# A fused attention and expert layer on eight cores: another sequence of loads and engine work, larger batches of the product with V

## What was changed

- The product with V is done in batches of 8 key tiles (phases with 8), 8 and 8 (phases with 16), and 8, 4, 4 in the last, where there were batches of 4 and 8 before: 13 batches in place of 21.
- The first chunk of turned inputs is loaded ahead of the weights; the queries' load goes from ScalarE's queue into SyncE's; the angle tables come ahead of the second key chunk; the nine expert loads are spread over the phases as 4, 0, 1, 0, 1, 2, 1, 0, 0, where there were 4 and then one behind each of the first five transfers of maxima.
- The 10 transposes of the identity ahead of the first work on the inputs are gone (the 2 ahead of the first projection stay).
- All four lists are in another sequence. Some evacuations of PSUM may now be done by either engine (rows, attention turned, hidden), the low parts of the keys by GpSimd or VectorE, and the engine of a copy follows from the list in which it stands. The memset of V's column of ones comes earlier on GpSimd.

The core of the diff; of the lists only the heads are shown:

```diff
-SPIN = {("dev", 1): 10, ("K", 0): 2}
+SPIN = {("K", 0): 2}
...
-CUTS = {KEYS[0]: (4, 8), KEYS[1]: (4, 8, 16)}
-LAST_CUTS = (4, 8, 12, 16)
+CUTS = {KEYS[0]: (8,), KEYS[1]: (8, 16)}
+LAST_CUTS = (8, 12, 16)
...
-SUM_DVE = 3
 NLOAD = 9
-FIRST_LOADS = 4
+LOADS = (4, 0, 1, 0, 1, 2, 1, 0, 0)
...
+dev:1@6 center@0 K:0@6 K:1@0 dev:2@1 K:2@6 V:1@2 rows:0,0@1 rows:0,1@3 rows:0,2@0 rows:0,3@4 dev:3@5 dev:4@0 rows:1,0@4 rows:1,1@5 rows:1,2@1
+rows:1,3@6 max:0@4 max:1@5 max:2@3 rows:2,0@1 rows:2,1@4 rows:2,2@6 max:3@1 max:4@5 max:5@3 V:2@4 max:6@6 max:7@1 K:3@5 max:8@6 max:9@0 K:4@2 V:3@1
+max:10@6 V:4@3 max:11@4 max:12@0 max:13@1 max:14@6 max:15@5 rows:2,3@4 scores:0@0 scores:1@3 scores:2@4 scores:3@1 scores:4@0 scores:5@6 rows:3,0@3
+scores:6@4 scores:7@5 max:16@1 max:17@0 rows:3,1@3 max:18@6 scores:8@1 max:19@4 scores:9@5 scores:10@0 max:20@3 max:21@6 scores:11@1 scores:12@2
+max:22@5 scores:13@4 max:23@0 scores:14@3 scores:15@1 av:0 max:24@6 max:25@2 rows:3,2@0 max:26@3 rows:3,3@4 max:27@6 max:28@5 max:29@0 out:0@1
+max:30@2 rows:4,0@3 av:1 scores:16@6 max:31@0 scores:17@3 max:32@4 scores:18@2 scores:19@1 max:33@6 max:34@5 scores:20@0 rows:4,1@3 scores:21@2
+scores:22@4 scores:23@1 max:35@6 max:36@0 max:37@2 scores:24@5 scores:25@1 rows:4,2@4 max:38@6 scores:26@3 max:39@0 out:1@5 av:2 scores:27@6 max:40@1
...
+dev:1 center hi:0 dev:2 hi:1 dev:3 rows:0,0 hi:2 rows:0,1 rows:1,2 rows:1,3 rows:2,0 rows:2,1 rows:2,2 V:1 dev:4 V:2 V:3 V:4 hi:3 rows:2,3 exp:0 exp:1
...
+stats:0 var:1 rope:0 sum:0 rope:1 sum:1 var:2 rows:0,2 rows:0,3 rope:2 sum:2 rows:1,0 rows:1,1 lo:2 max:0 max:1 var:3 max:2 max:3 max:4 max:5 max:6
+whole:0,0 max:7 whole:0,1 max:8 whole:0,2 var:4 mt:0 rope:3 max:9 max:10 max:11 max:12 whole:1,0 whole:1,1 whole:1,2 mt:1 max:13 max:14 max:15 rope:4
...
+rstd:0 pad scale:0 rstd:1 scale:1 lo:0 rstd:2 scale:2 lo:1 queries:0 queries:1 rstd:3 scale:3 queries:2 rstd:4 scale:4 sum:3 lo:3 causal:0 causal:1
+causal:2 causal:3 queries:3 sum:4 causal:4 causal:5 causal:6 causal:7 causal:8 causal:9 causal:10 queries:4 causal:11 lo:4 causal:12 causal:13
...
+EITHER = ("copy", "sum", "lo", "x2l")
+ON = {task: engine for engine in ORDER for task in ORDER[engine] if task[0] in EITHER}
+COPY_ON = [[ON["copy", a, b] for b in range(OVER)] for a in range(NA)]
...
+        def made(engine, kind, n):
+
+            on = ON[kind, n]
+            engine.wait_ge(s[f"{kind}_{on}"], sum(ON[kind, m] == on for m in range(n + 1)))
+
+        def low_part(n):
+
+            w = TILES[n]
+            at = 1 if n == 0 else 2
+            b = pre(n).rearrange("p t h r -> p (t h) r")
+            return b[:, :, at * DK:(at + 1) * DK], roped[:, n % 2, 0:w * P].rearrange("p (th d) -> p th d", d=DK), b[:, :, 0:DK].bitcast(F32)
 
...
+            load_turned(1)
             sp.dma_start(one[:, 0:O_WO], one_in[:, 0:O_WO]).then_inc(s["w_in"], 16)
-            load_turned(1)
+            sp.dma_start(xq[:], xq_in).then_inc(s["xq_in"], 16)
             load_turned(0)
-            load_turned(2)
             sp.dma_start(two[:, 0:T_MASK], two_in[:, 0:T_MASK]).then_inc(s["tab_in"], 16)
-            for n in range(3, NCH):
+            for n in range(2, NCH):
                 load_turned(n)
             sp.dma_start(two[:, T_MASK:], two_in[:, T_MASK:]).then_inc(s["two_in"], 16)
             sp.dma_start(one[:, O_WO:], one_in[:, O_WO:]).then_inc(s["wo_in"], 16)
             sp.dma_start(three[:], three_in).then_inc(s["three_in"], 16)
-            for k in range(FIRST_LOADS):
-                load_experts(k)
-            for f in range(len(PHASES)):
-                max_to_queries(f)
-                if FIRST_LOADS + f < NLOAD:
-                    load_experts(FIRST_LOADS + f)
+            for f, n in enumerate(LOADS):
+                if f:
+                    max_to_queries(f - 1)
+                for k in range(sum(LOADS[:f]), sum(LOADS[:f]) + n):
+                    load_experts(k)
...
-            act.dma_start(xq[:], xq_in).then_inc(s["xq_in"], 16)
...
+            def low(n):
+
+                dve.wait_ge(s["hi_act"], n + 1)
+                dve.tensor_tensor(*low_part(n), ALU.subtract).then_inc(s["lo_dve"], 1)
...
+            def evacuate_rows(n, g):
+                written(dve, "rows", n, g)
+                dst = qT[:, g] if n == 0 else kst[:, g, (n - 1) * CW:n * CW]
+                dve.tensor_copy(dst, bank("rows", n, g)[:, 0:TILES[n] * P]).then_inc(read_sem("rows", n, g), 1)
+
+            def attention_turned(a):
+                written(dve, "aT", a)
+                dve.tensor_copy(attnT[:, a * P:(a + 1) * P], bank("aT", a)[:, 0:P]).then_inc(read_sem("aT", a), 1)
```

More of the change, by code:

```diff
@@ L119 @@
 LAST_KEYS = [START[NG + 1 + ((b + 1) * WSIZE - 1) // S] - 1 for b in range(OVER)]
-COPY_ON = (["dve"] * 6 + ["pool"] * 10, ["act"] * 6 + ["dve"] * 6 + ["pool"] * 4)
-SIDE = dict(x2T=("act", "act"), rpT=("dve", "act"), wT=("dve", "act"), overw=("dve", "act"), gather=("dve", "act"), turned=("dve", "act"),
-            Y=("dve", "act"))
 def reads_of(task):
@@ L130 @@
 PE_ORDER = """
[L131 to L150, removed]
@@ new lines @@
+scores:22@4 scores:23@1 max:35@6 max:36@0 max:37@2 scores:24@5 scores:25@1 rows:4,2@4 max:38@6 scores:26@3 max:39@0 out:1@5 av:2 scores:27@6 max:40@1
+max:41@2 scores:28@3 max:42@4 scores:29@0 scores:30@6 scores:31@5 rows:4,3@1 out:2@3 max:43@0 max:44@6 max:45@2 av:3 max:46@0 scores:32@6 out:3@4
+scores:33@5 max:47@2 max:48@1 scores:34@3 scores:35@0 max:49@6 scores:36@2 aT:0@4 max:50@5 max:51@3 scores:37@1 y:0@4 scores:38@0 max:52@2 scores:39@6
+scores:40@4 scores:41@1 scores:42@5 max:53@0 av:4 scores:43@6 x2T:0@1 scores:44@2 scores:45@3 max:54@4 max:55@5 max:56@0 scores:46@6 max:57@1
@@ new lines @@
+scores:47@2 sgate:0@4 max:58@6 max:59@0 max:60@5 av:5 scores:48@6 scores:49@0 scores:50@1 max:61@2 scores:51@3 lg:0@5 max:62@6 max:63@4 scores:52@0
+scores:53@2 scores:54@1 max:64@5 scores:55@6 max:65@3 max:66@4 sup:0@0 scores:56@1 max:67@5 scores:57@6 scores:58@2 av:6 max:68@6 count:0@4 rank:0@0
+scores:59@1 out:4@5 max:69@2 scores:60@3 scores:61@6 max:70@4 scores:62@0 scores:63@1 max:71@5 max:72@3 scores:64@6 scores:65@0 max:73@1 scores:66@2
+av:7 scores:67@6 max:74@0 out:5@2 scores:68@3 gather:0,0@4 max:75@6 max:76@1 scores:69@5 scores:70@0 before:0@2 scores:71@3 max:77@4 scores:72@6
@@ new lines @@
+scores:73@5 max:78@1 max:79@0 scores:74@2 gu:0,0@3 gu:0,1@6 av:8 scores:75@0 number:0@1 rpT:0@2 part:6@3 scores:76@6 scores:77@0 hT:0,0@1 scores:78@4
+scores:79@3 gather:0,1@5 scores:80@6 scores:81@0 scores:82@2 scores:83@3 scores:84@4 scores:85@5 scores:86@6 scores:87@1 scores:88@0 gu:0,2@2 av:9
+gu:0,3@3 scores:89@6 scores:90@1 wT:0@2 scores:91@4 turned:0,0@0 scores:92@6 scores:93@2 over:0@5 hT:0,1@1 scores:94@4 scores:95@0 out:6@6 av:10 av:11
+av:12 down:0,0@6 down:0,1@2 hT:0,2@0 out:7@1 gather:0,2@3 overw:0@6 aT:1@2 hT:0,3@0 part:0@1 y:1@6 gu:0,4@0 down:0,2@6 gu:0,5@1 down:0,3@2 x2T:1@0
@@ new lines @@
+turned:0,1@3 hT:0,4@4 lg:1@0 part:1@5 turned:0,2@6 sgate:1@3 rank:1@0 count:1@6 hT:0,5@1 sup:1@2 part:2@6 gather:1,0@0 part:3@4 before:1@1 down:0,4@6
+down:0,5@0 gu:1,0@3 gather:1,1@6 rpT:1@1 part:4@2 number:1@3 hT:1,0@4 gu:1,1@6 gu:1,2@3 gu:1,3@4 down:1,0@5 hT:1,1@6 wT:1@0 turned:1,0@1 over:1@2
+sdown turned:1,1@3 part:5@2 hT:1,2@5 gather:1,2@0 hT:1,3@6 overw:1@1 combine:0 down:1,1@0 gu:1,4@4 gu:1,5@6 down:1,2@1 down:1,3@4 combine:1
+turned:1,2@5 hT:1,4@6 hT:1,5@0 combine:2 combine:3 down:1,4@6 down:1,5@0 combine:4 combine:5
@@ L154 @@
 """
 ACT_ORDER = """
[L156 to L163, removed]
@@ L164 @@
-copy:1,4 tanh:1,2 copy:1,5 Y:1,0 wT:1 tanh:1,3 overw:1 gather:1,2 turned:1,1 tanh:1,4 Y:1,1 tanh:1,5 Y:1,2 Y:1,3 turned:1,2 Y:1,4 Y:1,5
+dev:1 center hi:0 dev:2 hi:1 dev:3 rows:0,0 hi:2 rows:0,1 rows:1,2 rows:1,3 rows:2,0 rows:2,1 rows:2,2 V:1 dev:4 V:2 V:3 V:4 hi:3 rows:2,3 exp:0 exp:1
+exp:2 exp:3 exp:4 rows:3,0 exp:5 exp:6 exp:7 rows:3,1 exp:8 exp:9 exp:10 exp:11 exp:12 exp:13 hi:4 exp:14 sums:0 rows:3,2 exp:15 rows:3,3 rows:4,0
+exp:16 exp:17 exp:18 exp:19 exp:20 exp:21 exp:22 exp:23 rows:4,1 sums:1 exp:24 exp:25 exp:26 rows:4,2 exp:27 sums:2 exp:28 exp:29 exp:30 exp:31 sums:3
@@ new lines @@
+rows:4,3 exp:32 exp:33 exp:34 exp:35 exp:36 exp:37 exp:38 exp:39 exp:40 exp:41 exp:42 exp:43 x2T:0 exp:44 exp:45 exp:46 exp:47 stanh:0 exp:48 exp:49
+exp:50 exp:51 exp:52 exp:53 exp:54 exp:55 sums:4 x2h:0 exp:56 exp:57 exp:58 exp:59 exp:60 exp:61 exp:62 exp:63 exp:64 route:0 exp:65 exp:66 sums:5
+exp:67 exp:68 gather:0,0 exp:69 exp:70 exp:71 exp:72 tanh:0,0 exp:73 exp:74 tanh:0,1 exp:75 exp:76 exp:77 rpT:0 exp:78 exp:79 exp:80 exp:81 exp:82
+exp:83 exp:84 exp:85 exp:86 tanh:0,2 sums:6 exp:87 exp:88 exp:89 exp:90 exp:91 exp:92 hT:0,1 exp:93 exp:94 exp:95 tanh:0,3 sums:7 Y:0,1 hT:0,2 overw:0
@@ L165 @@
+aT:1 tanh:0,4 tanh:0,5 x2h:1 turned:0,1 turned:0,2 route:1 hT:0,4 stanh:1 Y:0,4 tanh:1,0 gather:1,1 copy:1,0 Y:0,5 tanh:1,1 tanh:1,2 rpT:1 copy:1,1
```

(70 more changed lines are left out.)

18 lines of the change are left out of this document (5 added, 13 removed).

## The program it belongs to

```python
x = x + attention(layernorm(x))      # x: (1, 2048, 128), 16 heads of 8, causal, rope
x = x + ffn(layernorm(x))

# attention
Q, K, V = proj(W_Q), proj(W_K), proj(W_V)
Q, K = rope(Q), rope(K)
scores = einsum('bhsd,bhtd->bhst', Q, K) / sqrt(8)
attn = softmax(where(causal, scores, -inf))
out = einsum('bhst,bhtd->bhsd', attn, V) @ W_O.T

# ffn: top 4 of 32 experts, hidden size 128, and a shared expert with hidden size 512
scores = softmax(flat @ router_w.T + router_bias)
topk_scores, topk_idx = top_k(scores, 4); topk_scores /= sum(topk_scores)
h = silu(einsum('nd,ehd->neh', flat, gate_w)) * einsum('nd,ehd->neh', flat, up_w)
expert_out = einsum('neh,edh->ned', h, down_w)
out = (take(expert_out, topk_idx) * topk_scores).sum(1)
out = out + silu(flat @ sgate_w.T) * (flat @ sup_w.T) @ sdown_w.T
```

## Where the time went without the edit

| what | value |
|---|---|
| time, median of 3 (lowest to highest) | 136.06 us (135.87 to 136.32) |
| the profiled execution's own time | 136.6 us |
| its span on the slowest core (all cores) | 134.5 us (132.1 to 134.5) |
| TensorE matmul busy | 127.5 us (95%), 1734 instructions |
| VectorE busy | 103.2 us (77%) |
| ScalarE busy | 81.4 us (61%) |
| GpSimd busy | 56.2 us (42%) |
| TensorE's share of the chain that ended last | 82% (DMA 5%, GpSimd 5%, VectorE 3%) |
| read from memory | 9.31 MB |

### One profiled run, no edit

How to read it: one execution, slowest core, us unless ns; L and a number is a source line. 1 busy time by engine, 2 the same in 40 slices (tenths; PEclk the granted TensorE clock), 3 DMA queues, 4 the chain that set the end, 5 groups by cost and what they waited for, 6 DMA issues and landing times.

```text
span 134.5 us, 4718 instructions; the slowest of 8 cores (132.1 to 134.5 us)
## 1 busy us (share of the span) xinstructions
PE 127.5 (95%) x1734; PEld 103.0 (77%) x1734; DVE 103.2 (77%) x325; ACT 81.4 (61%) x223; POOL 56.2 (42%) x125
## 2 busy tenths in 40 slices
...
GB/s 110 178 241 316 309 333 112 7 214 32 229 13 234 46 204 136 104 12 2 2 5 6 0 5 0 10 1 7 0 5 5 0 0 5 2 5 0 20 7 20
DMA packets 4614, 9.87 MB, mean 73 GB/s; under 512 B 1776, under 2 KB 2800, under 8 KB 4592
## 3 DMA queue, kind: packets, MB, share of 16 engines
...
HBM read 9.31 MB, written 0.26 MB: 71 GB/s over the span
## 4 chain that ended last, share of the span: by engine, by line
PE 82%; DMA 5%; POOL 5%; DVE 3%; issue 2%; ACT 1%; POOLq 0%; DVEq 0%
PE ring L738 55%; PE acc L738 14%; PE ring L748 4%; DMA maxima<-mturned 4%; PE ring L793 3%; PE ring L933 2%; POOL prek L544 2%; PE ring L977 2%; DMA qbd<-maxima 2%; POOL qbd L554 1%; ACT square L620 1%; POOL rstd L512 1%; DVE pmax L1085 1%; PE ring L845 1%; DVE hot L1161 1%
## 5 line engine op out<-in xcount | busy, mean ns | idle before, releaser
L647 ACT ACTIVATE prob<-ring 128x512 f32<-128x512 f32 (+3 forms) x96 | 39.3, 481 | 13.9 <-PE ring L738 13.4
L1085 DVE TENSOR_REDUCE pmax<-ring 128x1 f32<-128x512 f32 x48 | 31.6, 681 | 1.8 <-PE ring L738 1.6
L738 PE MATMUL ring<-qbd,kst 128*128 128x512 f32 (+2 forms) x96 | 29.6, 377 | 1.3 <-DMA qbd<-maxima 1.3
L738 PE MATMUL ring<-kst,qbd 128*128 128x512 f32 (+1 forms) x80 | 27.8, 401 | 0.4 <-issue 0.2
L566 POOL TENSOR_SCALAR_AFFINE_SELECT prob<-prob 128x64 f32<-128x64 f32 x64 | 15.8, 257 | 26.0 <-ACT prob L647 24.6
L738 PEld LDWEIGHTS ring<-qbd,kst 128*128 128x128 f32 x96 | 16.5, 189 | 4.9 <-DMA qbd<-maxima 1.7
L1082 DVE CUSTOM_DVE_ANT_0 masked<-ring,two 128x256 f32<-128x256 f32 (+1 forms) x32 | 17.4, 547 | 2.2 <-PE ring L738 2.1
L738 PEld LDWEIGHTS acc<-prob,vext 128*9 128x9 f32 x768 | 15.5, 91 | 3.2 <-issue 2.3
L738 PE MATMUL acc<-prob,vext 128*9 128x128 f32 (+7 forms) x768 | 17.9, 242 | 0.0
L738 PEld LDWEIGHTS ring<-kst,qbd 128*128 128x128 f32 x80 | 14.1, 188 | 4.3 <-issue 0.8
L594 POOL COPY loose_w<-ew 128x384 f32 x14 | 7.4, 552 | 11.8 <-PE ring L738 11.8
(11 more groups left out here) (169 smaller groups left out, 227.6 us busy)
## 6 DMA issues: line engine op xcount, KB each, us to landing
...
```

Of the source, the lines that this page charges most:

```text
L647: act.activation(prob[:, u % NPROB, :, col0(u):], scores[:, :, col0(u):], ACT.Exp, scale=SCALE).then_inc(read_sem("scores", u), 1)
L738: return nc.tensor.matmul(o, a, b, start=start, stop=stop, skip_group_check=True)
L1085: dve.tensor_reduce(found, bank("max", q)[:, 0:w], AX, ALU.max).then_inc(read_sem("max", q), 1)
```

## Measured

Slower: a run takes 2.9% more time than it did.

The changed kernel takes 140.27 us (139.64 to 141.98) where the kernel before took 136.17 us beside it (135.87 to 136.32): a ratio of 1.0289, 95% interval 1.0247 to 1.0331. It is slower.

The account below looks back on a forecast made before the run. TensorE was taken to bound the kernel, so only its idle time and empty work could be won. Sum: 136.1 - 1.2 - 1.1 - 0.2 + 0.9 = 134.5 us, range 132.4 to 136.6 us.

Parts of the forecast that it names:

- the start: Kernel start: first key chunk ahead of the weights, identity transposes gone; scores under way 1.2 us sooner.
- the wait for maxima: Middle, 40 to 50 us: no expert load directly ahead of the maxima's round trip through memory; gain 1.1 us.
- larger batches: Product with V: merging three separated pairs of batches, about 0.1 us a merge, gains 0.2 us in all.
- new waits: All four engines' new sequence, with gather, router and expert steps of the tail changing places: 0.9 us lost.
- The rival way to a slower kernel: Batches of eight fill probability buffers; TensorE waits 0.3 us in each of eight phases; near 136.9 us; slower overall 0.19.

## Afterwards

### Why the prediction was wrong

The prediction was 134.5 us (132.4 to 136.6), faster, by gains at the start, at the wait for maxima and from larger batches, less 0.9 us for new waits. The kernel took 140.27 us.

**The main cause.** Ahead of its first copy of expert weights an engine reads block numbers, which say whose weights to copy, into its registers. In the changed kernel VectorE's read of 15 such numbers begins at block 1 and not at block 0. It stops VectorE for 3.92 us, TensorE stands for 2.86 us behind it, and then TensorE's clock falls. With only the beginning put back to block 0, though that reads 16 numbers, the gap is 1.63 us, TensorE's wait 0.62 us, and the kernel takes 136.84 us: its ratio to the kernel before goes from 1.0289 to 1.0049. That is 0.0240 * 136.2 = 3.3 us of the 4.1 us lost. The prediction has no term for it and doesn't name the new deal of the copies. The diff showed it: the engine of a copy follows from the lists, VectorE's blocks became 1, 3, 5, 10, 12, 13, 15, and the helper reads from the first to the last.

**New waits, 0.9 us: the step that failed most.** They were charged as a lump for a sequence without slack. On the slowest core the trace shows 2.86 us of wait for the gathered activations, 1.7 us given away by the lower clock, and 0.94 us of wait for GpSimd near the end: 5.5 us, six times the term. The last is borne out by a run. With the first query tile's copies alone dealt anew (VectorE reads 7 numbers from block 0) the kernel takes 137.33 us, 1.0089 of the kernel before. With the second tile's dealt anew too, so that among other things GpSimd reads 6 numbers from block 0 in place of 9 from block 2, the wait for GpSimd is gone and it takes 135.95 us, 0.9968. That is some 1.6 us, more than the wait itself, and what made the rest was not taken apart.

**The clock.** It has no term in the sum; the cores of the kernel before show a mean clock of 0.998 to 1.000. In the three executions of the changed kernel from 139.64 to 140.39 us, 19 of 24 records of a core have a mean clock under 0.99. The median span of the five others is 134.7 us, of the 17 with 0.987 or 0.988 it is 136.8 us, and two with 0.975 took 137.7 and 138.0 us. In the profiled execution six of the eight cores fall to half the clock (1.2 in place of 2.4 GHz) after the wait for the gathered activations, which was 2.73 to 2.87 us on them; on the slowest it ended at 90.39 us. Core 5 had the same wait of 2.87 us and kept its full clock: its span is 133.8 us. Core 4 kept it too behind its wait of 2.72 us, and had fallen earlier, behind its wait for maxima. Its stretches (us, busy us by PE, PEld, DVE, ACT, POOL, clock, DMA share, GB/s) and its waits:

```profile
44.00:48.00 4.00, 2.89 (x22) 2.00 (x26) 2.01 (x10) 2.01 (x4) 1.37 (x6) 0.78 0.53 198
48.00:52.00 4.00, 4.00 (x76) 3.68 (x68) 2.55 (x9) 1.43 (x6) 1.22 (x6) 0.79 0.03 4
92.00:96.00 4.00, 4.00 (x101) 2.62 (x100) 1.12 (x4) 2.54 (x6) 2.77 (x4) 1.00 0.02 4
...
45.11 0.74 PE L749 MATMUL ring<-qbd,kst 128*128 128x512 f32 x2 [1.86 <-DMA qbd<-maxima]
...
91.58 1.22 PE L749 MATMUL ring<-qbd,kst 128*128 128x512 f32 x4 [2.72 <-DVE xg L1287]
```

The time is that of the slowest of eight cores, so that one fall anywhere is enough. The Trainium skill, "TensorE: Matmul & The Clock Gate", section "What's actually happening", says that the gate follows how busy the array has been of late; the rows agree in that each of the seven falls comes behind a wait of 1.86 us or more, and cores 4 and 5 show that such a wait alone doesn't force it.

**The start, 1.2 us: the sign right, the size too small, and one reason of it wrong.** The first key chunk was to land 2 to 3 us earlier once it stands ahead of the weights, since its first matmul was at 7.63 us. But it had landed long before: issued at 1.26 us, it took 3.6 us, so that it was there at about 4.9 us; in the changed kernel it is issued at 0.82 us, takes 3.1 us and is there at about 3.9 us. These are its issues (KB, us to landing), before and after:

```profile
xT<-xT_in SPq DMA_DIRECT2D x1, 256.0 KB, 3.6
...
xT<-xT_in SPq DMA_DIRECT2D x1, 256.0 KB, 3.1
```

The landing gained 1.0 us. What stood between 4.9 and 7.63 us was TensorE's own list, with the product of the weights and the ten transposes of the identity ahead of the chunk. With both out of the way the first matmul moved to 4.22 us, by 3.4 us. The queries' load was to come a little sooner; now behind two others in SyncE's queue, it came later: VectorE starts on it at 5.93 us in place of 4.09 us. The first matmul of the maxima moved from 18.65 to 16.82 us, 1.8 us. TensorE is busy 7.80 of the 8 us from 12 to 20 us, where it had 6.70.

**The wait for maxima, 1.1 us: failed.** The row maxima go to memory and back, and the step was that this round trip waits behind expert loads. The new sequence has no load directly ahead of it. SyncE's issues in the changed kernel show the way to memory, the way back and the load behind them, and the last line TensorE's wait:

```profile
39.20 0.31 SPq L473 DMA_DIRECT2D maxima<-mturned  x1
42.44 0.51 SPq L475 DMA_DIRECT2D qbd<-maxima  x1
42.99 0.41 SPq L466 DMA_DIRECT2D ew<-ew_in  x1
...
45.17 0.74 PE L749 MATMUL ring<-qbd,kst 128*128 128x512 f32 x2 [1.83 <-DMA qbd<-maxima]
```

The round trip went from 7.12 to 5.97 us, but the write still took 3.24 us where the fastest took 1.4 us, at 0 to 32 GB/s in the queues. The way back took 2.73 us where it had taken 2.15 us. And TensorE reached the wait at 43.3 us in place of 45.7 us, so it waits 1.83 us where it waited 1.32 us. The wait is now on all eight cores, 0.36 to 1.86 us, where four cores had it before, 0.21 to 1.32 us. What delays the write with the queues all but empty, and whether the load right behind it slows the way back, was not tried.

**The batches, 0.2 us: right in size.** The 768 matmuls with V have 17.9 us before and 17.7 us after. The rival way to a slower kernel, batches of eight that fill the probability buffers so that TensorE waits for ScalarE, didn't come: of TensorE's waits in the changed kernel (2.9, 1.8, 1.6, 1.0, 0.9, 0.5 us and two of 0.2 us) none is for the exponentials, and with the same batches and both tiles' copies dealt anew the kernel takes 135.95 us.

**What is left open.** With both tiles' copies dealt anew, though three reads still begin at blocks 6, 7 and 9, the kernel is at 0.9968 (0.9929 to 1.0007), so some 0.4 us of gain is likely and not certain, while the start alone has 1.8 us to give. The spans of the cores show where it goes. Over all cores of its ten executions the median is 131.75 us, 1.2 us under the 133.0 us of the kernel before beside it, but the median of the slowest core is 133.8 us, under by only 0.2 us. In its profiled execution five cores left the wait for maxima at 43.7 to 44.1 us and have spans of 131.2 to 131.6 us; the three that left it at 45.1 to 45.8 us have 133.1 to 133.9 us. So in that execution the cores that are late in this round trip are also the longest, and the time is theirs; why they are late was not tried.
